# Expert selection six key steps earlier in a fused attention and expert-lookup kernel

### Which function is being tuned?

```python
qh = (q_tok @ Wq.T + bq).reshape(-1, H, 2, HALF)
sub_scores = jnp.einsum('nhcf,hcef->nhce', qh, keys)      # 128 scores per head and half
s, idx = jax.lax.top_k(sub_scores, 8)
all_scores = s[:, :, 0, :, None] + s[:, :, 1, None, :]    # 64 sums
all_idx = idx[:, :, 0, :, None] * E + idx[:, :, 1, None, :]
best_s, best_pos = jax.lax.top_k(all_scores, 8)
indices = jnp.take_along_axis(all_idx, best_pos, axis=-1) # 64 table rows per token
x = gelu(jnp.einsum('nd,nhkd->nhk', q_tok, w_down_embed[indices]))
out = jnp.einsum('nhk,nhkd->nd', x * softmax(best_s), w_up_embed[indices])
```

### Which lines change?

Five tables of steps are changed. The selection work of each half tile (VectorE's sums, best eight, two picks and row list, ScalarE's exponential) keeps its instructions and stands at earlier steps; half tile 0 is worked in heads 2 and 3, half tile 1 in heads 6 and 7.

```diff
-SUMS_AT = {(2, 11): 0, (6, 11): 1}
-TOP_AT = {(3, 3): 0, (7, 3): 1}
-BEST_AT = {(3, 6): 0, (7, 6): 1}
-PICK_AT = {(3, 5): (0, 0), (3, 8): (0, 1), (7, 5): (1, 0), (7, 8): (1, 1)}
-ROWS_AT = {(3, 10): 0, (7, 10): 1}
+SUMS_AT = {(2, 10): 0, (6, 10): 1}
+TOP_AT = {(2, 12): 0, (6, 12): 1}
+BEST_AT = {(3, 3): 0, (7, 3): 1}
+PICK_AT = {(3, 1): (0, 0), (3, 3): (0, 1), (7, 1): (1, 0), (7, 3): (1, 1)}
+ROWS_AT = {(3, 4): 0, (7, 4): 1}
```

### What does the profiler show before the change?

The page is one execution under the profiler, slowest core; times in us unless marked ns, Lnnn a source line. Parts: engine busy times, 40 slices in busy tenths (PEclk is TensorE's granted clock), DMA queues, the critical chain, the costliest instruction groups (busy, mean ns, idle before and its releaser), DMA issues.

```text
span 8925.8 us, 202874 instructions
## 1 busy us (share of the span) xinstructions
PE 7734.4 (87%) x47971; PEld 3278.9 (37%) x47971; DVE 7646.2 (86%) x36497; ACT 5491.8 (62%) x13569; POOL 6408.8 (72%) x6660
## 2 busy tenths in 40 slices
PE   6988889889889888888888988988988888888873
PEld 3433333333333333333333333333333333333331
DVE  5888888888888898889898888888888888888873
ACT  1666666666666666666566666666666666666652
POOL 0377777777777777777767777777777777777777
PEclk8999999999999999999999999999999999999996
DMA  4143443435434444433633433434453333333332
GB/s 99 56 123 113 116 118 114 119 115 132 125 100 116 119 116 115 119 115 115 150 89 115 120 115 115 120 115 116 128 132 95 111 111 113 111 112 112 111 106 82
DMA packets 579089, 1009.35 MB, mean 113 GB/s; under 512 B 240313, under 2 KB 359036, under 8 KB 577660
## 3 DMA queue, kind: packets, MB, share of 16 engines
q0 software_dynamic: 315392, 856.06, 33.4%
q1 hardware_dynamic: 262396, 138.57, 6.2%
HBM read 948.35 MB, written 45.71 MB: 111 GB/s over the span
## 4 chain that ended last, share of the span: by engine, by line
PE 32%; DVE 29%; POOL 18%; issue 17%; ACT 1%; SPq 1%; DVEq 1%; DMA 0%; ACTq 0%; POOLq 0%
POOL gathered L791 18%; DVE mxp L1167 8%; PE bank L1553 7%; PE bank L1674 7%; PE bank L1704 5%; PE bank L1578 5%; DVE gathered L1101 4%; DVE shared L1302 3%; PE bank L1596 2%; DVE xd L1101 2%; DVE shared L1297 2%; PE bank L1632 2%; DVE p L1321 1%; DVE oneh L1338 1%; DVE picked L1340 1%
## 5 line engine op out<-in xcount | busy, mean ns | idle before, releaser
L791 POOL DMA_INDIRECT gathered<-in_table,idx x6656 | 6408.6, 963 | 2501.4 <-issue 2046.8
L919 ACT ACTIVATE probs<-bank 128x512 f32<-128x512 f32 x5408 | 3162.3, 593 | 2252.5 <-PE bank L1704 2149.8
L1167 DVE TENSOR_REDUCE mxp<-bank 128x1 f32<-128x512 f32 (+1 forms) x5824 | 3477.6, 634 | 487.1 <-PE bank L1578 414.6
L1578 PE MATMUL bank<-key_stack,query_stack 96*128 96x512 bf16 (+1 forms) x5824 | 2071.8, 375 | 787.5 <-DVE mxp L1167 686.5
L887 ACT ACTIVATE gathered<-gathered,gv 128x128 f32<-128x128 f32 x6656 | 2352.5, 392 | 236.0 <-DVE gv L1149 217.7
L1704 PE MATMUL bank<-query_stack,key_stack 128*128 128x256 bf16 x10816 | 2115.5, 281 | 84.9 <-issue 80.6
L1553 PE MATMUL bank<-gathered,idf 128*128 128x512 f32 x3328 | 1949.9, 672 | 180.4 <-ACT gathered L887 167.5
L1101 DVE CUSTOM_DVE_ANT_0 gathered<-x2c,gathered 128x128 f32<-128x128 f32 x6656 | 1804.2, 279 | 252.1 <-DMA gathered<-in_table,idx 249.7
L1674 PE MATMUL bank<-probs,values 128*32 128x256 f32 x21632 | 1929.2, 405 | 0.1
L1704 PEld LDWEIGHTS bank<-query_stack,key_stack 128*128 128x128 bf16 x10816 | 878.7, 102 | 2009.3 <-issue 1653.9
L1578 PEld LDWEIGHTS bank<-key_stack,query_stack 96*128 96x128 bf16 x5824 | 578.8, 99 | 1189.8 <-DVE mxp L1167 973.9
(11 more groups left out here) (158 smaller groups left out, 4469.7 us busy)
## 6 DMA issues: line engine op xcount, KB each, us to landing
gathered<-in_table,idx POOLq DMA_INDIRECT x6656
piece_slab<-in_x SPq DMA_DIRECT2D x36, 560.0 KB
query_stack<-q_parts SPq DMA_DIRECT2D x1248, 16.0 KB
key_stack<-key_cols SPq DMA_DIRECT2D x144, 84.0 KB
q_parts<-qparts SPq DMA_DIRECT2D x52, 192.0 KB
key_cols<-piece_parts SPq DMA_DIRECT2D x42, 168.0 KB
hres<-h_rows SPq DMA_DIRECT2D x52, 128.0 KB
out_rows<-ostage SPq DMA_DIRECT2D x104, 64.0 KB
```

The lines of the kernel that those rows point to most:

```text
L791: pool.indirect_dma_start(gat[0:rows, (j % RING) * PAIR + k, :], None, table, bass.IndirectOffsetOnAxis(ap=idx[a][0:rows, col:col + 1], ax ...
L919: act.activation(probs[:, n % 4, :], SCORES[n % 2][:, :], ACT.Exp, scale=E ** -0.5)\
L1167: dve.tensor_reduce(mxp[:, a, c:c + 1], ROWS[turn][:, 0:CW[c]], AX_X, ALU.max).then_inc(r_free, 1)
L1578: pe.matmul(ROWS[turn][:, 0:CW[c]], qst[0:SROWS, head, a * P:(a + 1) * P], kst[0:SROWS, head, c * CH:c * CH + CW[c]], start=True, stop=Tru ...
```

### What were the times without the change?

| what | before |
|---|---|
| time, median of 3 (lowest, highest) | 8,941.27 us (8,929.94, 8,950.03) |
| profiled execution, its span | 8,927.66 us, 8,925.8 us |
| granted TensorE clock, mean | 0.948 |
| TensorE busy | 7,734.4 us (87%) |
| VectorE busy | 7,646.2 us (86%) |
| ScalarE busy | 5,491.8 us (62%) |
| GpSimd busy | 6,408.8 us (72%) |
| TensorE's wait for a row-chunk bank (L1578 for VectorE's L1167), 2,270 to 4,430 us | 171.1 us, 162 times |
| VectorE's wait for a row chunk (L1167 for L1578), the same stretch | 102.9 us, 113 times |
| VectorE's wait for gathered rows (L1101), 340 to 6,590 us | none |
| the same, 6,590 to 8,925 us | 249.8 us, 100 times |

### Faster or slower?

The edit cost 2.9% of the run time.

The changed kernel takes 9,202.03 us (median of four runs, 9,195.75 to 9,206.65) against 8,940.62 us: a ratio of 1.0292, with a 95% interval of 1.0274 to 1.031. It is 261 us slower.

The account below looks back on a forecast made before the run. The main loop of TensorE and VectorE sets the pace in the first three images, GpSimd in the last. Crowding adds 45 us, less a 9.5 us lead: about 35 us slower, 8,976 us, between 8,915 and 9,055.

Parts of the forecast that it names:

- The direction, slower: Whole kernel: about 35 us slower, with a chance of 0.58 for slower by over 0.2%.
- nothing waits for GpSimd in the first three images: First three images: VectorE's waits for gathered rows all lie behind 6,590 us, so TensorE and VectorE set the pace.
- The lead of 9.5 us: Last image: row list six steps of about 1.6 us sooner, so GpSimd's unbroken stretch ends at most 9.5 us earlier.
- 0.6 us more on each half tile: Crowded steps of the first three images: TensorE stalls more and VectorE then idles; 76 half tiles make 45 us.
- the emptier steps 8 to 10 lose their share: Heads 3 and 7: some 8 us of selection work now stands in eight steps where VectorE is full already.
- 0.59 us for all of VectorE's idle time: Shown stretch of VectorE's queue before the change: idle only 0.59 us.
- a row chunk that finds no bank: TensorE's three score banks: it waits 1.73, 1.35 and 1.18 us behind VectorE's lumps, and stalls more when crowded.

### Why it was slower, and where the prediction was wrong

**Main cause.** The change made the kernel 261 us slower (8,941 to 9,202 us) through two limits in the same steps, which hide each other. First, VectorE's order. VectorE is busy without a gap from the selection's 64 sums to the negated maximum of the next head, and the reductions that give TensorE its row-chunk banks back stand in that stretch. The second pick and the row list stood behind this maximum, where VectorE would else wait for TensorE; now they stand ahead of it. With the dot products that run between their instructions they are 3.4 us of VectorE's work (20.82 us from sums to maximum in the changed kernel, 17.46 us with the two put back), and from one maximum to the next that head took 26.64 us instead of 23.68. Moving these two alone in the kernel before, to the step just ahead of the maximum, cost 169 us (9,104 us). Second, TensorE's clock. The first pick at step 1 adds to TensorE's waits in steps 0 to 4, its granted clock falls to the lower of its two levels behind them, and it does the steps that follow at half speed: 0.90 in that stretch before, 0.78 after.

**What TensorE waits for.** It isn't the same in all kernels. In the changed kernel it is the row-chunk banks (754.1 us in the whole span, 686.5 before) and hardly ever the maximum (2.7 us in 2 waits). With the second pick and the list just ahead of the maximum and all else as before it is the maximum too (271.4 us in 102 waits, 40.2 in 41 before). What the two have in common is the end of VectorE's full stretch: work put ahead of it delays TensorE, and behind it VectorE idles.

**How they share the loss.** With the second pick and the list put back behind the maximum the changed kernel took 9,097 us, 105 us less. With extra products that hold the clock up, and the changed order, it took 9,169 us, 33 us less. With both it took 8,992 us, 210 us less. The single gains sum to 138 us, not 210: whichever limit is taken away, the other still holds most of the loss. The rest to the kernel before is 56 us; the earlier sums and best eight alone, with picks and list where they were, cost 40 us (8,980 us). The early place of the first pick, and of the exponential that moved with it, is the difference between that run and the one with only the second pick and the list back: 163 less 40 us over the kernel before, 123 us, of which the extra products gave back 105.

**The direction, slower: right.** Also right was that nothing waits for GpSimd in the first three images. VectorE's waits for gathered rows were 249.7 us before and are 157.4 us after, all in the last image's stretch; putting the list alone back to step 10 gave 9,194 us. So no part of the loss comes from the gathers.

**The lead of 9.5 us: right in kind, and buried.** The first list came 8.2 us sooner (355.3 and 347.1 us), but the stretch ahead of the last image grew by 290 us. From list 77 on the two kernels take 2,285.5 and 2,279.4 us.

**The size, "0.6 us more on each half tile": wrong.** This is the step that failed. The 290 us over 76 half tiles are 3.8 us each, six times as much. Two things were missing in it. The prediction saw that VectorE is full up to step 7 and that the emptier steps 8 to 10 lose their share, but put 0.6 us on it without working it out from a row; 3.4 us of VectorE's work went from the one into the other, across the negated maximum at step 8. And the prediction had no term for TensorE's clock, though in the trace of before, too, a wait of 1.87 us for a row chunk's bank is followed by scores of 0.64 instead of 0.38 us:

```profile
3732.77 0.45 PE L1578 MATMUL bank<-key_stack,query_stack 96*128 96x512 bf16 x1 [1.87 <-DVE mxp L1167]
...
3734.72 0.64 PE L1704 MATMUL bank<-query_stack,key_stack 128*128 128x256 bf16 x2
```

The prediction also took 0.59 us for all of VectorE's idle time from 4,135 to 4,175 us. There is a longer one, right behind a maximum that no pick follows (4,170.32 us): the gap that the second pick filled behind the maximum of its own head.

```profile
4172.81 0.45 DVE L1238 TENSOR_SCALAR piece_keys<-bank,cols 128x224 f32<-128x224 f32 x1 [2.33 <-PE bank L1618]
```

**The reason, a row chunk that finds no bank: right in kind, and not the whole.** The prediction had TensorE stall at the three score banks because picks and row chunks fall into the same steps. In the changed kernel it does wait longer there, but by 68 us of the 261 (686.5 to 754.1 us); most of the lengthening shows in TensorE as slower products (254 us more busy time). Nor is it enough to draw the two apart: with eight of the eleven row chunks in the steps behind the picks, instead of five, the changed kernel took 9,248 us, no less. There TensorE waits by way of ScalarE, 229.3 us in 102 waits: that engine stands at the GELU's exponential for VectorE's argument (3.14 us in one place) and holds the softmax behind it.

**What a page says of it.** The Trainium skill, page "TensorE: Matmul & The Clock Gate", section "HAM oscillation — how this bites in real kernels", tells of a matmul kernel in which TensorE waits for a DMA between bursts of products, is throttled back in each wait and begins the next burst slow. The trace shows the same behind waits for VectorE: with the second pick and the list put back the stretch had a clock of 0.82, and 1.00 with the waits filled by extra products. In that pair the time at the lower clock fell by 13.4 us per supertile (24.5 to 11.1) and the supertile by 3.4 us (169.8 to 166.4); with the changed order it fell by 12.5 us (27.0 to 14.5) and the supertile by 1.1 us (172.8 to 171.7). Both differences hold the extra products' own cost: in the kernel before they made the supertile 3.3 us longer (164.3 to 167.6). The section of the Trainium skill puts the penalty at half of the throttled time. Estimated by that half, the gains would be 6.7 and 6.3 us; with the products' cost in the measured ones, these runs can't tell whether it is right here.

**Open.** How the 33 us and the 105 us split between the clock's gain and the products' cost isn't measured. It isn't shown either that the products help by the clock alone, and not also by setting the row chunks further apart; later row chunks without them, in the changed order, didn't help (9,248 us). Nor was TensorE's clock held up to the end of the crowded part; in the changed order it was still at 0.84 in that stretch.

### What carries over to other kernels?

Before moving work earlier on an engine that is full, look for the instruction that another engine waits for between the old place and the new: work that crosses it can lengthen the path, while the gap that it leaves behind stays empty. Here 3.4 us per half tile crossed, and that move alone cost 169 us, an estimated 2.2 us for each of the 76 half tiles. See in the trace which of the other engine's waits carries it: here it was the row-chunk banks in one kernel and the maximum in another. Where two engines alternate at nearly the same load, take both limits away in one run as well as each alone; each alone may seem to be worth little (105 and 33 us here, 210 together). A wait of TensorE can cost a second time when its clock falls behind it, so read the granted clock of the stretch beside the waits.

### What was not expected of the hardware?

Extra TensorE products into PSUM columns that nobody reads, about six ahead of each of six row chunks, made a kernel faster: 9,097 to 8,992 us, with 51,607 instead of 47,971 products of TensorE in the trace, and the granted clock of the stretch rose from 0.82 to 1.00. The same products cost 101 us in the kernel before.
